# The residual x added after the first product's tiles are stored, and the column term added in their eviction

**Profile.** How to read it: one execution, slowest core, us unless ns; L and a number is a source line. 1 busy time by engine, 2 the same in 40 slices (tenths; PEclk the granted TensorE clock), 3 DMA queues, 4 the chain that set the end, 5 groups by cost and what they waited for, 6 DMA issues and landing times.

```text
span 990.9 us, 11721 instructions
## 1 busy us (share of the span) xinstructions
PE 945.8 (95%) x4912; PEld 440.3 (44%) x4912; DVE 505.3 (51%) x938; ACT 240.9 (24%) x158; POOL 2.0 (0%) x10
## 2 busy tenths in 40 slices
PE   0799999999989899999999999999999999999998
PEld 0354445544434344444444444444444444444443
DVE  5754875576875989677542515425153251531111
ACT  4782686342443222222111101011010110100000
POOL 0000000000000000000000000000000000000000
PEclk9899999999999989999999999999999999999999
DMA  8969998788769621134644426244252442423210
GB/s 315 330 202 400 359 366 289 248 313 315 265 154 213 165 80 43 43 85 135 157 105 128 110 68 149 58 123 94 86 145 56 121 111 75 106 50 78 64 42 32
DMA packets 131608, 155.49 MB, mean 157 GB/s; under 512 B 76017, under 2 KB 78065, under 8 KB 127345
## 3 DMA queue, kind: packets, MB, share of 16 engines
q1 hardware_dynamic: 50352, 102.52, 32.9%
q10 hardware_dynamic: 81216, 52.43, 19.6%
HBM read 104.60 MB, written 33.55 MB: 139 GB/s over the span
## 4 chain that ended last, share of the span: by engine, by line
PE 73%; DMA 12%; DVE 7%; issue 3%; ACT 3%; SPq 1%; ACTq 0%; DVEq 0%
PE acc L1040 21%; PE acc L1038 21%; PE acc L1039 21%; DMA x_scratch<-resid 8%; PE acc L1006 7%; DMA resid<-in_x 1%; DVE bn_x L604 1%; DMA scratch<-in_L_ffn_bias 1%; ACT full L401 1%; DVE W L739 1%; ACT full L393 1%; DMA W<-in_x 1%; DMA scratch<-in_L_ffn_weight_norm 1%; DVE resid L654 1%; ACT W L411 1%
## 5 line engine op out<-in xcount | busy, mean ns | idle before, releaser
L1038 PE MATMUL acc<-W,yT 128*128 128x512 f16 x1024 | 388.8, 380 | 0.0
L1040 PE MATMUL acc<-W,yT 128*128 128x512 f16 x1024 | 388.7, 380 | 0.0
L1039 PE MATMUL acc<-W,yT 128*128 128x512 f16 x1024 | 388.7, 380 | 0.0
L1006 PE MATMUL acc<-W 128*128 128x512 f16 x1024 | 234.2, 384 | 0.0
L911 DVE SCALAR_TENSOR_TENSOR resid<-acc,drv,resid 128x512 f32<-128x512 f32 x64 | 48.1, 751 | 354.0 <-PE acc L1040 353.4
L1040 PEld LDWEIGHTS acc<-W,yT 128*128 128x128 f16 x1024 | 100.1, 98 | 121.2 <-issue 0.5
L1039 PEld LDWEIGHTS acc<-W,yT 128*128 128x128 f16 x1024 | 100.2, 98 | 120.9 <-issue 0.3
L1038 PEld LDWEIGHTS acc<-W,yT 128*128 128x128 f16 x1024 | 100.2, 98 | 120.8 <-issue 0.3
L1006 PEld LDWEIGHTS acc<-W 128*128 128x128 f16 x1024 | 98.8, 98 | 119.9 <-issue 7.3
L393 ACT ACTIVATE full<-yT,par,drv 128x2048 int16<-128x2048 f32 x32 | 66.8, 2088 | 41.3 <-DVE W L638 21.0
L654 DVE SCALAR_TENSOR_TENSOR resid<-acc,drv,resid 128x512 f32<-128x512 f32 x64 | 47.6, 746 | 56.8 <-DMA resid<-in_x 31.3
(11 more groups left out here) (119 smaller groups left out, 454.6 us busy)
## 6 DMA issues: line engine op xcount, KB each, us to landing
yT<-in_ctx ACTq DMA_DIRECT2D x26, 1024.0 KB, 8.5
resid<-in_x SPq DMA_DIRECT2D x64, 256.0 KB, 5.8
x_scratch<-resid SPq DMA_DIRECT2D x64, 256.0 KB, 6.1
resid<-x_scratch SPq DMA_DIRECT2D x64, 256.0 KB, 3.9
out<-resid SPq DMA_DIRECT2D x64, 256.0 KB, 2.3
W<-in_x SPq DMA_DIRECT2D x8, 1024.0 KB, 9.4
W<-in_x ACTq DMA_DIRECT2D x8, 1024.0 KB, 11.7
yT<-in_ctx SPq DMA_DIRECT2D x6, 1024.0 KB, 13.4
```

The lines of the kernel that those rows point to most:

```text
L1006: nc.tensor.matmul(acc[i][:, :], u1T_rows(s // NC, r, None)[:, t * P:(t + 1) * P], u2[:, s % 2, t, :], start=(t == 0), stop=False)
L1038: nc.tensor.matmul(acc[bank][:, :], yh, wh, start=(t == 0), stop=False)
L1039: nc.tensor.matmul(acc[bank][:, :], yh, wl, start=False, stop=False)
L1040: last = nc.tensor.matmul(acc[bank][:, :], yl, wh, start=False, stop=(t == T - 1))
```

**Starting point.**

| what | value |
|---|---|
| time, median of 3 runs | 992.58 us (992.47 to 993.92) |
| profiled execution, its own time | 992.68 us |
| its span | 990.9 us |
| PE busy | 945.8 us (95%) |
| DVE busy | 505.3 us (51%) |
| ACT busy | 240.9 us (24%) |
| POOL busy | 2.0 us (0%) |
| granted clock, mean | 0.993 |

**Computes.**

```python
def layernorm(x): return (x - mean(x)) / sqrt(var(x) + 1e-5)
def fake_quant(x, scale, zp): return (clip(round(x / scale + zp), 0, 255) - zp) * scale

# x: (2, 1024, 2048), ctx: (2, 2048, 2048), float32
x = x + matmul(fake_quant(layernorm(x), s1, z1), fake_quant(ctx, s2, z2))      # stage 1
w = dequantize_3bit(weight_q3, weight_norm)   # (2048, 2048); q in 0..7, w = (q/7)*2n - n, groups of 32
x = x + einsum('bsi,oi->bso', layernorm(x), w) + bias                          # stage 2
```

**Patch.** The eviction of the first stage no longer adds x. It adds a column term that lies in SBUF, so x is not loaded in that stage, and the stored array holds the product alone. One matmul in each chunk spreads the shift over 128 rows in PSUM, and ScalarE copies it, scaled, into one of two column-term buffers; the matmul of ones for each tile is gone. GpSimd adds x to whole rows later, for the first four rows at once and for the others in pieces of 512 columns, and writes each row back to the scratch array. The statistics wait for these additions, and the second stage's residual loads wait for the rows written back. In VectorE's queue some roundings move ahead of the first eviction of a step.

```diff
+        def column_term(s):
+            return misc[:, (2 + s % 2) * N:(3 + s % 2) * N]
...
+        x_row = rows[:, :].rearrange("p a n -> p (a n)").bitcast(fp32)
+        x_piece = [scratch[:, 4 * N:5 * N], norms_2[:, :].rearrange("p o n -> p (o n)")]
...
-            load_resid(0, 0)
-            load_resid(0, 1)
...
                 for i in range(I):
                     store_x1(h, i)
-                    load_ahead(h, i)
...
             def load_resid2(n):
                 y, c = OUT_TILES[n]
                 k = I * H1 + n
+                if c == 0:
+                    sp.wait_ge(x1_saved[y % I], 16 * (y // I + 1))
...
+            for n in range(I - 1):
+                load_resid2(n)
...
+            def save_x1(y, src):
+                pool.dma_start(x1_rows[y * P:(y + 1) * P, :], src).then_inc(x1_saved[y % I], 16)
+
+            for i in range(I):
+                if i == 0:
+                    pool.wait_ge(u1T_done, 2 * NT)
+                pool.dma_start(x_row, x_rows[i * P:(i + 1) * P, :]).then_inc(x0_loaded, 16)
+                pool.wait_ge(y0_loaded[i], 16)
+                pool.wait_ge(x0_loaded, 16 * (i + 1))
+                pool.tensor_tensor(y0_in[:, i], y0_in[:, i], x_row, ALU.add).then_inc(x_added, 1)
+                pool.wait_ge(x_added, i + 1)
+                save_x1(i, y0_in[:, i])
+
+            def load_piece(q):
+                y, c = I + q // NC, q % NC
+                if q >= 2:
+                    pool.wait_ge(x_added, I + q - 1)
+                pool.dma_start(x_piece[q % 2], x_rows[y * P:(y + 1) * P, c * N:(c + 1) * N]).then_inc(piece_loaded[q % 2], 16)
+
+            pool.wait_ge(wl_ready, NC * UNITS)
+            load_piece(0)
+            load_piece(1)
+            for y in range(I, NT):
+                y_row = y_in[y % 2]
+                pool.wait_ge(x1_loaded[y % 2], 16 * ((y - I) // 2 + 1))
+                for c in range(NC):
+                    q = (y - I) * NC + c
+                    pool.wait_ge(piece_loaded[q % 2], 16 * (q // 2 + 1))
+                    pool.tensor_tensor(y_row[:, c * N:(c + 1) * N], y_row[:, c * N:(c + 1) * N], x_piece[q % 2],
+                                       ALU.add).then_inc(x_added, 1)
+                    if q + 2 < (NT - I) * NC:
+                        load_piece(q + 2)
+                pool.wait_ge(x_added, I + (y - I + 1) * NC)
+                save_x1(y, y_row)
...
+            def spread_shift(s):
+                act.wait_ge(spread_done, s + 1)
+                if s >= 2:
+                    act.wait_ge(tile_done, RT * (s - 1))
+                act.activation(column_term(s), psC[:, :], ACT.Copy, scale=s12).then_inc(spread_ready, 1)
...
                     ctx_step(0)
+                    if j == 0:
+                        spread_shift(s)
...
-            def finish_x1(h, i):
-                dve.wait_ge(resid_loaded[i], h * 16 + 16)
+            def finish_x1(h, i, s):
+                dve.wait_ge(spread_ready, s + 1)
+                if s > 0:
+                    dve.wait_ge(stored[i], h * 16)
+                elif h > 0:
+                    dve.wait_ge(stored[i], 16)
                 dve.wait_ge(acc_ready, h * I + (i + 1))
-                STT(resid[:, i], acc[i][:, :], s12, resid[:, i], ALU.mult, ALU.add).then_inc(tile_done, 1)
+                STT(resid[:, i], acc[i][:, :], s12, column_term(s), ALU.mult, ALU.add).then_inc(tile_done, 1)
...
-                dve.wait_ge(x1_loaded[i % 2], g * 32 + (16 * (i // 2) - 16))
+                dve.wait_ge(x_added, I + (g * I + i - I + 1) * NC)
                 y_partial(y_in[i % 2], i, True)
...
                 dve.wait_ge(yh_ready, y + 1)
+                dve.wait_ge(x1_saved[y % I], 16 * (y // I + 1))
...
                     elif s < B * NC - 1:
-                        finish_x1(h, 0)
                         take_ctx(h + 2, 0, s + 1, j * 2)
+                        finish_x1(h, 0, s)
...
-                            dve.wait_ge(y0_loaded[i], 16)
+                            dve.wait_ge(x_added, i + 1)
                             y_partial(y0_in[:, i], i, i == I - 1)
...
                         for i in range(I):
-                            finish_x1(h, i)
                             if (j, i) == (0, 0):
                                 take_y(0, 1)
+                            finish_x1(h, i, s)
...
                 if s > 0:
-                    pe.wait_ge(shift_ready, s)
+                    pe.wait_ge(spread_ready, s)
...
             def slices1(i, s, r, ts):
                 for t in ts:
-                    nc.tensor.matmul(acc[i][:, :], u1T_rows(s // NC, r, None)[:, t * P:(t + 1) * P],
-                                     u2[:, s % 2, t, :], start=(t == 0), stop=False)
-
-            def finish1(i, s, r):
+                    last = nc.tensor.matmul(acc[i][:, :], u1T_rows(s // NC, r, None)[:, t * P:(t + 1) * P],
+                                            u2[:, s % 2, t, :], start=(t == 0), stop=(t == T - 1))
+                if ts[-1] == T - 1:
+                    last.then_inc(acc_ready, 1)
...
+            def spread_columns(s):
                 pe.wait_ge(shift_ready, s + 1)
-                nc.tensor.matmul(acc[i][:, :], ones_h[:, :], shift, start=False, stop=True).then_inc(acc_ready, 1)
+                nc.tensor.matmul(psC[:, :], ones_h[:, :], shift, start=True, stop=True).then_inc(spread_done, 1)
...
                 slices1(i, s, j * I + i, range(T))
+                if (j, i) == (0, 1):
+                    spread_columns(s)
...
-                if i > 0:
-                    if i == 1:
-                        finish1(0, s, j * I)
-                    finish1(i, s, j * I + i)
```

More of the change, by code:

```diff
@@ L176, in build @@
         shift_ready = sem("shift_ready")
+        spread_done = sem("spread_done")
+        spread_ready = sem("spread_ready")
+        x0_loaded = sem("x0_loaded")
+        piece_loaded = [sem(f"piece_loaded{j}") for j in range(2)]
+        x_added = sem("x_added")
+        x1_saved = [sem(f"x1_saved{i}") for i in range(I)]
         xstat_link = sem("xstat_link")
@@ L212, in _ @@
         def _(sp):
[L213 to L229, removed]
             def store_x1(h, i):
@@ L296, in _ @@
             first_ctx(5, 3)
-            load_resid(0, 2)
             sp.dma_start(norms_all.rearrange("p (o k) -> p o k", k=D // GROUP), wn_chunks).then_inc(normsall_loaded, 16)
@@ L490, in _ @@
             transposed_x(1, 1, 0)
+            spread_shift(0)
             round_x(2, 0, None)
@@ L550, in _ @@
             y_high(0, 1)
+            spread_shift(B * NC - 1)
             act.wait_ge(ctx_rounded, 4 * B * NC)
@@ L812, in step @@
                         x_partial(3, 0)
-                        finish_x1(h, 0)
+                        finish_x1(h, 0, s)
                         take_x(2, 0)
                         x_partial(3, 1)
-                        finish_x1(h, 1)
+                        finish_x1(h, 1, s)
                         take_x(2, 1)
@@ L819, in step @@
                         take_ctx(2, 0, 1, 0)
-                        finish_x1(h, 2)
+                        finish_x1(h, 2, s)
                         take_x(3, 0)
-                        finish_x1(h, 3)
+                        finish_x1(h, 3, s)
                         take_x(3, 1)
@@ L838, in step @@
                             weights_scale()
-                        finish_x1(h, 0)
                         take_ctx(h + 2, 0, s + 1, j * 2)
+                        if part:
+                            x_partial(part, 0)
+                        finish_x1(h, 0, s)
                         if h == 7:
                             weights_in(0)
-                        if part:
-                            x_partial(part, 0)
-                        finish_x1(h, 1)
+                        finish_x1(h, 1, s)
                         if pair:
@@ L903, in residual @@
             def residual(h, i, n, bias_part):
-                dve.wait_ge(resid_loaded[i], h * 16 + 16)
+                dve.wait_ge(resid_loaded[i], (h - H1) * 16 + 16)
                 STT(resid[:, i], resid[:, i], rowadd[:, bass.ds(n, 1)], bias_part,
@@ L1005, in slices1, with sum_rows @@
                 for t in ts:
-                    nc.tensor.matmul(acc[i][:, :], u1T_rows(s // NC, r, None)[:, t * P:(t + 1) * P],
-                                     u2[:, s % 2, t, :], start=(t == 0), stop=False)
-            def finish1(i, s, r):
-                pe.wait_ge(shift_ready, s + 1)
-                nc.tensor.matmul(acc[i][:, :], ones_h[:, :], shift, start=False, stop=True).then_inc(acc_ready, 1)
[L1012 to L1017, removed]
+                    last = nc.tensor.matmul(acc[i][:, :], u1T_rows(s // NC, r, None)[:, t * P:(t + 1) * P],
+                                            u2[:, s % 2, t, :], start=(t == 0), stop=(t == T - 1))
+                if ts[-1] == T - 1:
+                    last.then_inc(acc_ready, 1)
+            def sum_rows(s, r):
+                b = s // NC
```

(23 more changed lines are left out.)

**Estimate beforehand.** The prediction took TensorE to bound the first stage and summed 992.6 - 12.3 (column matmuls) - 2.8 (shift wait) + 1.5 (changed order) = 979 us, with a range of 974 to 988 us.

**Effect.** The edit cost 0.63% of the run time.

The change made the kernel slower: 998.98 us (median of 4 runs, 998.4 to 1001.06) against 992.98 us for the kernel before beside it. The ratio is 1.0063, with a 95% interval of 1.0046 to 1.0081. The profiled execution took 998.61 us, its span is 996.6 us, and the mean granted clock is 0.988.

The account below looks back on a forecast made before the run.

Parts of the forecast that it names:

- The saving: First stage, TensorE: one column matmul left per column chunk, 56 removed at 0.22 us each, 12.3 us, all on the path.
- VectorE does the same work and TensorE stays the bound: First stage: TensorE is the bound; the eviction keeps its form, so VectorE's work is unchanged, without the wait for the residual.
- the prediction's rival for a slower kernel: GpSimd's four rows end some 30 us after 255.06 us, VectorE holds evictions, TensorE loses some 19 us: 998 us; slower 0.10.
- mostly hidden: First stage: transfers the change takes out are mostly hidden already and buy little by themselves.
- VectorE would move forward with TensorE: Change of stage: the eviction's 8.01 us wait for x disappears, so VectorE should move forward with TensorE.
- 1.5 us for the changed order: Allowance for the changed order: 1.5 us given back in the sum.
- the 2.78 us wait for the shift in the last chunk: Last chunk: TensorE goes on with products and the spread comes later, so most of the wait goes; 2.8 us in the sum.
- GpSimd's additions stall nothing on TensorE in the second stage: Second stage: GpSimd adds x well ahead of use, so no stall of TensorE is expected.

Follow-up runs that it names:

- run 56: Not a follow-up run: part of the sentence that TensorE does run 56 matmuls less, 4856 instead of 4912, in the changed kernel against the kernel before.

**Why the prediction was wrong.**

The prediction was 979 us, 1.4% faster; the kernel became 0.63% slower.

**The saving was there, and was eaten.** The prediction counted 56 matmuls of 0.22 us less on TensorE, 12.3 us. TensorE does run 56 matmuls less. In chunk 1, where no product waits in either kernel, the time from its column sums to those of the next chunk fell from 30.5 us (without the wait of 1.36 us at its end) to 28.9 us: 1.6 us for seven matmuls, as forecast. The step that failed is another: that VectorE does the same work and TensorE stays the bound, so that the work on x, which the change brings into the first stage, costs nothing. The sum has no term for it; only the prediction's rival for a slower kernel names this work.

**The main cause is the work of adding x early.** With the eviction order of the last chunk put right, the kernel took 1.0009 (0.9979 to 1.0039) of the time before with this work and 0.9886 (0.9857 to 0.9915) without it: 1.2%, some 12 us. It has two halves that partly hide each other.

- *VectorE is held under GpSimd's additions.* The prediction said that VectorE does the same work. Its instructions are nearly the same, but four of them took 4.08 to 4.74 us instead of 0.41 to 0.75 us, each under one of GpSimd's four additions of 4.5 to 4.8 us: 16.1 us lost, a wait of 6.46 us for the shift on TensorE, and then 96 matmuls in 23.48 instead of 20.88 us, at a granted clock of 0.89. With the additions cut to one column the long instructions and this wait were gone; with the additions put alone into the kernel before, an instruction of VectorE became 1.90 to 4.62 us long under each of the four. The Trainium skill, page "SBUF — State Buffer", section "Who interferes with whom", says that a VectorE instruction in a two-port mode, or with two inputs in SBUF against a GpSimd instruction that reads SBUF, waits for the whole GpSimd instruction if that came first. The trace agrees: tensor-scalar operations within SBUF and a scalar-tensor-tensor operation with both inputs in SBUF (4.62 us) were held, and an eviction with its tile in PSUM (0.75 us, begun 0.36 us after an addition) was not.
- *The rows cost transfers in a busy stretch.* The prediction called the transfers that leave the stage mostly hidden, and its sum has no term for those that come in. The evictions no longer load x, but the first four rows do: 4 MB of row loads and 4 MB of row saves fall into the first stage, all between some 190 and 260 us but for the first load. From 212 to 248 us the DMA share in the profile rose from 0.91 to 1.03. ScalarE, which in the changed kernel shows no wait for context there, waited up to 8.88 us for it when the additions were cut to one column, and TensorE 4.10 to 5.54 us for the next chunk; with the rows' transfers cut as well, TensorE was busy for 36.00 of 36 us at a share of 0.80.

**At the change of stage the prediction had the direction wrong.** It said that VectorE would move forward with TensorE, since an eviction no longer waits 8.01 us for x. That wait did go. But the load of the next weights stands in SyncE's queue behind the first store of the last chunk's first step, and the change put 5 us of work on a row ahead of the eviction that this store waits for. The load was issued at 300.37 instead of 290.27 us, and TensorE waited 7.23 us for the norms. With only this order put back, this wait was gone and the ratio fell from 1.0063 to 1.0009, some 5 us; the prediction had given back 1.5 us for the changed order. In the kernel before, TensorE later waited 4.54 us for the norms of the weights after those; the changed kernel has no such wait, which is a part of the 7 us that the second stage gave back.

**The spread does not come later, and its copy stands in another engine's way.** The prediction expected most of the 2.78 us wait for the shift in the last chunk to go, because TensorE goes on with products and the spread comes later. This term gave nothing. The spread stands behind the second product of a chunk, where the first two column matmuls stood before, and in the last chunk it came 10.85 us after the column sums began, as those did before (10.84 us). Only 1.15 us of it show as a wait, because the 32 products ahead of it took 8.54 instead of 7.08 us; where they took 7.08 us, as with the additions cut to one column, the wait was 2.79 us. What the prediction did not see either is that the copy of the spread on ScalarE waits for TensorE's second product and holds the copies of transposed x behind it: 1.78 and 0.22 us on TensorE in chunk 2 and again in chunk 3, after which 48 products of chunk 3 took 12.06 instead of 10.52 us at a granted clock of 0.87. With the work on x left out and the copy moved behind the others, these waits were gone and the two chunks took 6.4 us less than without the move; the ratio went from 0.9886 to 0.9835, with intervals that overlap.

**The prediction's rival came near the time by chance.** It said 998 us, for statistics that wait 30 us for the rows. The statistics never waited in the first stage: the last addition ended at 250.81 us and the statistics of two rows began at 259.16 us. The forecast that GpSimd's additions stall nothing on TensorE in the second stage held: from 600 to 800 us TensorE was busy for 200.00 us before and after.

How the 12 us divide between held instructions and transfers stays open, since each hides behind the other: taking out the additions alone changed the ratio from 1.0063 to 1.0021, with intervals that touch, or from 1.0009 to 0.9963 with the order put right, with intervals that overlap; taking out the transfers as well brought it from 0.9963 to 0.9886. What makes TensorE wait 3.31 us ahead of the last chunk, and 2.13 us still with the work on x left out, where it waited 0.65 us before, stays open too.

**What to carry to other kernels.**

Work that moves to an idle engine is not free for its neighbours: look for what the busy engine runs at the same moments, and whether both work in SBUF. When an instruction is put ahead of another in an in-order queue, follow what hangs on the second one, through the store to the loads behind it in the queue. Transfers that leave one place and come back as larger ones should be counted in the stretch where they land, not over the stage. And where an instruction is said to come later, look up in both kernels behind which one it stands.

**What the runs showed of the hardware.**

An engine that is held in this way shows no wait in the profile: a tensor-scalar operation on 128x512 int32 values had a duration of 4.74 instead of 0.42 us, beginning 0.22 us after GpSimd's addition and ending 0.28 us after it. So a long instruction with no idle time before it is worth a look at the other engine's timeline. GpSimd's addition of 128x2048 float32 took 4.51 to 4.82 us in the changed kernel. The Trainium skill, page "GPSIMD Engine Reference", section "Elementwise — side-by-side cycle accounting", gives 4497 ns for an addition of 2048 float32 elements, and that trace agrees. Put into the kernel before, with one buffer as both inputs, the additions took 3.60 to 4.26 us, less than that figure.
